# Range of the attention scores from sums and differences of key pairs

## The edit

The keys of an image are paired: position j with position 166 + j, for j from 0 to 166. GpSimd makes the sum and the difference of the two keys in each pair, and TensorE multiplies the queries with these instead of with the keys (2 x 167 = 334 columns). For scores x and y of a pair the larger is (x + y + |x - y|) / 2 and the negated smaller is (|x - y| - (x + y)) / 2. ScalarE writes |x - y| from PSUM to SBUF. VectorE adds it to the sums and keeps the row maxima, in four fused instructions, one per head; a fifth, over the four heads together, subtracts and keeps one maximum per query. A group's banks are free when these five have ended. The whole numbers are float16 instead of bfloat16, and are written once, where the attention reads them; rounding and copying of the next image are spread between the groups. The stage has no loop: its 72 groups are written out.

```diff
--- before.py
+++ after.py
@@ -41,6 +41,7 @@
 H1 = 12
 D1 = C // H1
 HG = H1 // 4
+KP = (T + 1) // 2
 E1 = 3
 LN_EPS = 1e-5
 L2_EPS = 1e-12
@@ -1159,10 +1160,10 @@
             "qa": sb("qa", [128, 24]),
             "qo": sb("qo", [128, 8]),
             "smax": sb("smax", [TP, TILES * H1]),
-            "smin": sb("smin", [TP, TILES * H1]),
-
-            "qi": sb("qk_int", [128, 4, 2 * HG, T], BF16),
-            "qk_all": sb("qk_all", [128, B, 2 * HG, T], BF16),
+            "smin": sb("smin", [TP, B * NT * HG]),
+
+            "qi": sb("qk_int", [128, 4, 2 * HG, T], F16),
+            "qk_all": sb("qk_all", [128, B, 2 * HG, T], F16),
             "v_all": sb("v_all", [TP, TILES, C], F16),
         }
         with nc.sbuf_tensor("yqk", [128, 2 * HG, B * T], F32) as yqk:
@@ -1380,55 +1381,102 @@
 
 def scores_range(nc, m, q):
 
-    P, qy, qi, smin = m["P"], q["qy"], q["qi"], q["smin"]
-    UN = 4
+    P, qy, qk, smin, smax = m["P"], q["qy"], q["qk_all"], q["smin"], q["smax"]
+    G = NT * HG
     with ExitStack() as ctx:
-        s = stage(nc, ctx, "rng", "dve i8 qi v8 all mm red")
-        i8 = ctx.enter_context(nc.sbuf_tensor("qk_i8", [128, 2 * HG, T], I8))
-        v8 = ctx.enter_context(nc.sbuf_tensor("v_i8", [TP, NT, C], I8))
-        with nc.Fori(0, B // UN) as i:
-            with nc.Block() as block:
-                @block.scalar
-                def _(act):
-
-                    for u in range(UN):
-                        if u >= 1:
-                            act.wait_ge(s["qi"], u)
-                            act.wait_ge(s["all"], 2 * u)
-                        act.activation(i8[:, :, :], q["yqk"][:, :, bass.ds(T * (UN * i + u), T)], ACT.Identity,
-                                       bias=qy[:, 2:3], scale=qy[:, 1:2]).then_inc(s["i8"], 1)
-                        act.wait_ge(s["i8"], u + 1)
-                        act.activation(qi[:, u, :, :], i8[:, :, :], ACT.Identity, bias=qy[:, 5:6]).then_inc(s["qi"], 1)
-                        act.activation(v8[:, :, :], q["yv"][:, bass.ds(NT * (UN * i + u), NT), :], ACT.Identity,
-                                       bias=qy[0:TP, 2:3], scale=qy[0:TP, 1:2]).then_inc(s["v8"], 1)
-                        act.wait_ge(s["qi"], u + 1)
-                        act.activation(q["qk_all"][:, bass.ds(UN * i + u, 1), :, :].rearrange("p a g t -> p (a g) t"),
-                                       qi[:, u, :, :], ACT.Copy).then_inc(s["all"], 1)
-                        act.wait_ge(s["v8"], u + 1)
-                        act.activation(q["v_all"][:, bass.ds(NT * (UN * i + u), NT), :], v8[:, :, :], ACT.Identity,
-                                       bias=qy[0:TP, 5:6]).then_inc(s["all"], 1)
-                    act.wait_ge(s["all"], 2 * UN)
-
-                @block.vector
-                def _(dve):
-                    for g in range(UN * NT * HG):
-                        dve.wait_ge(s["mm"], g + 1)
-                        src = P[0:TP, 4 * (g % 2):4 * (g % 2) + 4, 0:T]
-                        at = bass.ds(4 * HG * NT * UN * i + 4 * g, 4)
-                        dve.tensor_reduce(q["smax"][:, at], src, AX.X, ALU.max).then_inc(s["red"], 1)
-                        dve.tensor_reduce(smin[:, at], src, AX.X, ALU.min, negate=True).then_inc(s["red"], 1)
-                    dve.wait_ge(s["red"], 2 * UN * NT * HG)
-
-                @block.tensor
-                def _(pe):
-                    for u in range(UN):
-                        pe.wait_ge(s["qi"], u + 1)
-                        for n in range(NT * HG):
-                            g = NT * HG * u + n
-                            if g >= 2:
-                                pe.wait_ge(s["red"], 2 * (g - 1))
-                            group_scores(pe, P, qi, u, n, 4 * (g % 2)).then_inc(s["mm"], 1)
-            reset(nc, s)
+        def sb(name, shape, dt=F32):
+            return ctx.enter_context(nc.sbuf_tensor(name, shape, dt))
+
+        s = stage(nc, ctx, "rng", "dve i8 qk pair v8 v mm gap red")
+        i8 = sb("qk_i8", [128, 2 * HG, T], I8)
+        v8 = sb("v_i8", [TP, NT, C], I8)
+        pairs = sb("k_pairs", [128, 2, HG, 2, KP], F16)
+        gap = sb("score_gap", [TP, 2, 4, KP])
+        top = sb("score_top", [TP, 2, 4, KP])
+        low = sb("score_low", [TP, 2, 4, KP])
+        with nc.Block() as block:
+            @block.scalar
+            def _(act):
+                def rounded(b, k):
+
+                    act.activation(i8[:, HG * k:HG * k + HG, :], q["yqk"][:, HG * k:HG * k + HG, T * b:T * b + T],
+                                   ACT.Identity, bias=qy[:, 2:3], scale=qy[:, 1:2]).then_inc(s["i8"], 1)
+
+                def whole(b, k):
+                    act.wait_ge(s["i8"], 2 * b + k + 1)
+                    act.activation(qk[:, b, HG * k:HG * k + HG, :], i8[:, HG * k:HG * k + HG, :], ACT.Identity,
+                                   bias=qy[:, 5:6]).then_inc(s["qk"], 1)
+
+                def values(b):
+
+                    act.activation(v8[:, :, :], q["yv"][:, NT * b:NT * b + NT, :], ACT.Identity,
+                                   bias=qy[0:TP, 2:3], scale=qy[0:TP, 1:2]).then_inc(s["v8"], 1)
+                    act.wait_ge(s["v8"], b + 1)
+                    act.activation(q["v_all"][:, NT * b:NT * b + NT, :], v8[:, :, :], ACT.Identity,
+                                   bias=qy[0:TP, 5:6]).then_inc(s["v"], 1)
+
+                for k in range(2):
+                    rounded(0, k)
+                for k in range(2):
+                    whole(0, k)
+                for g in range(B * G):
+                    b, n = divmod(g, G)
+                    act.wait_ge(s["mm"], g + 1)
+                    if g >= 2:
+                        act.wait_ge(s["red"], 5 * (g - 1))
+                    act.activation(gap[:, g % 2, :, :], P[0:TP, 4 * (g % 2):4 * (g % 2) + 4, KP:2 * KP],
+                                   ACT.Abs).then_inc(s["gap"], 1)
+                    if n < 2 and b + 1 < B:
+                        act.wait_ge(s["qk"], 2 * b + n + 1)
+                        rounded(b + 1, n)
+                    if 2 <= n < 4 and b + 1 < B:
+                        whole(b + 1, n - 2)
+                    if n == 5:
+                        if b >= 1:
+                            act.wait_ge(s["v"], b)
+                        values(b)
+                act.wait_ge(s["v"], B)
+
+            @block.gpsimd
+            def _(pool):
+                for b in range(B):
+                    pool.wait_ge(s["qk"], 2 * b + 2)
+                    if b >= 2:
+                        pool.wait_ge(s["mm"], G * (b - 1))
+                    first, second = qk[:, b, HG:2 * HG, 0:KP], qk[:, b, HG:2 * HG, T - KP:T]
+                    pool.tensor_tensor(pairs[:, b % 2, :, 0, :], first, second, ALU.add).then_inc(s["pair"], 1)
+                    pool.tensor_tensor(pairs[:, b % 2, :, 1, :], first, second, ALU.subtract).then_inc(s["pair"], 1)
+
+            @block.vector
+            def _(dve):
+                for g in range(B * G):
+                    dve.wait_ge(s["gap"], g + 1)
+                    if g >= 2:
+                        dve.wait_ge(s["red"], 5 * (g - 1))
+                    sums = P[0:TP, 4 * (g % 2):4 * (g % 2) + 4, 0:KP]
+                    for r in range(4):
+                        dve.tensor_tensor_reduce(out=top[:, g % 2, r, :], in0=sums[:, r, :], in1=gap[:, g % 2, r, :],
+                                                 scale=0.5, scalar=-3.0e38, op0=ALU.add, op1=ALU.max,
+                                                 accum_out=smax[:, 4 * g + r:4 * g + r + 1]).then_inc(s["red"], 1)
+                    dve.tensor_tensor_reduce(out=low[:, g % 2, :, :], in0=gap[:, g % 2, :, :], in1=sums,
+                                             scale=0.5, scalar=-3.0e38, op0=ALU.subtract, op1=ALU.max,
+                                             accum_out=smin[:, g:g + 1]).then_inc(s["red"], 1)
+                dve.wait_ge(s["red"], 5 * B * G)
+
+            @block.tensor
+            def _(pe):
+                for g in range(B * G):
+                    b, n = divmod(g, G)
+                    t, hg = divmod(n, HG)
+                    pe.wait_ge(s["pair"], 2 * b + 2)
+                    if g >= 2:
+                        pe.wait_ge(s["red"], 5 * (g - 1))
+                    for r in range(4):
+                        rows = slice(32 * r, 32 * r + 32)
+                        mm = pe.matmul(P[0:TP, 4 * (g % 2) + r, 0:2 * KP], qk[rows, b, hg, TP * t:TP * t + TP],
+                                       pairs[rows, b % 2, hg, :, :].rearrange("p a k -> p (a k)"), start=True, stop=True)
+                    mm.then_inc(s["mm"], 1)
+        reset(nc, s)
 
         n = TILES * H1
         with nc.Block() as block:
@@ -1437,7 +1485,7 @@
                 step = Chain(dve, s["dve"])
                 step(dve.memset(q["ext"][:, :], 0.0))
                 step.wait()
-                step(dve.tensor_copy(q["ext"][0:TP, 0:n], smin[:, :]))
```

(1 more changed line is left out.)

## The computation

```python
def fq_act(x):
    qmin, qmax = (-2 ** (BITS_A - 1), 2 ** (BITS_A - 1) - 1)
    mn = jnp.minimum(x.min(), 0.0)
    mx = jnp.maximum(x.max(), 0.0)
    scale = jnp.maximum((mx - mn) / float(qmax - qmin), EPS)
    ...
y = x @ fq_weight(w_qkv).T + b_qkv
y, _ = fq_act(y)
qkv = y.reshape(B, N, 3, H, hd).transpose(2, 0, 3, 1, 4)
q, k, v = (qkv[0], qkv[1], qkv[2])
attn = jnp.einsum('bhnd,bhmd->bhnm', q, k) * attn_scale
attn, s_attn = fq_act(attn)
attn = int_log_softmax(attn, s_attn)
o = jnp.einsum('bhnm,bhmd->bhnd', attn, v)
```

## The kernel as it stood

| | us |
|---|---|
| median of the timed runs | 1803.94 |
| the timed runs | 1806.47, 1803.94, 1792.37 |
| span of the profiled execution | 1783.1 |
| VectorE busy, whole program | 1033.4 (58%) |
| ScalarE busy, whole program | 684.2 (38%) |
| TensorE matmuls busy, whole program | 952.8 (53%) |
| GpSimd busy, whole program | 51.8 (3%) |
| VectorE in the range stage, first start of the row maxima to the last | 798.1 to 1010.6 |

### Profiler output for the unedited kernel

How to read it: one execution, slowest core, us unless ns; L and a number is a source line. 1 busy time by engine, 2 the same in 40 slices (tenths; PEclk the granted TensorE clock), 3 DMA queues, 4 the chain that set the end, 5 groups by cost and what they waited for, 6 DMA issues and landing times. The chain is left out here.

```text
span 1783.1 us, 19166 instructions
## 1 busy us (share of the span) xinstructions
PE 952.8 (53%) x5772; PEld 663.3 (37%) x5772; DVE 1033.4 (58%) x2454; ACT 684.2 (38%) x1196; POOL 51.8 (3%) x64
## 2 busy tenths in 40 slices
PE   2477968877687836841111124444334444313978
PEld 2245546544333425630000023333333333213766
DVE  5354333200000025659989989999699999773211
ACT  1112222100000002334060089999699999101222
POOL 6400000000000000000000000000000000000000
PEclk9989955688888867875555555555555555555989
DMA  9200000299989510000000000000000000001520
GB/s 217 73 1 1 0 1 1 64 252 264 262 236 253 156 18 0 0 1 1 0 0 0 0 1 1 1 1 1 3 1 1 1 1 1 1 0 30 150 72 24
DMA packets 81471, 93.09 MB, mean 52 GB/s; under 512 B 5603, under 2 KB 67101, under 8 KB 81390
## 3 DMA queue, kind: packets, MB, share of 16 engines
q1 hardware_dynamic: 79726, 90.96, 19.8%
q0 software_dynamic: 1664, 1.18, 0.4%
HBM read 89.69 MB, written 2.44 MB: 52 GB/s over the span
## 5 line engine op out<-in xcount | busy, mean ns | idle before, releaser
L1507 PE MATMUL psum<-qk_int 32*111 32x333 bf16 x576 | 76.2, 518 | 468.6 <-DVE smin L1419 162.4
L1507 PEld LDWEIGHTS psum<-qk_int 32*111 32x111 bf16 x576 | 27.0, 164 | 506.3 <-issue 276.5
L1609 DVE SCALAR_TENSOR_TENSOR e<-e,qa,pw 111x333 f32<-111x333 f32 x288 | 145.3, 559 | 3.6 <-ACT e L1697 3.6
L1689 ACT ACTIVATE w<-psum,shc,qa 111x333 uint16<-111x333 f32 x252 | 137.1, 617 | 15.2 <-PE psum L1507 15.2
L1708 ACT ACTIVATE sm<-e,lsum 111x333 uint16<-111x333 f32 x288 | 141.3, 563 | 2.3
L1418 DVE TENSOR_REDUCE smax<-psum 111x1332 f32 x72 | 110.3, 1532 | 12.3 <-PE psum L1507 12.3
L1031 DVE COPY gT<-psum 128x384 f32<-128x384 f32 x32 | 16.3, 552 | 169.1 <-PE psum L1060 169.0
L1419 DVE TENSOR_REDUCE smin<-psum 111x1332 f32 x72 | 110.2, 1531 | 0.0
L1697 ACT ACTIVATE e<-r,qa 111x1332 f32<-111x1332 uint16 x72 | 101.2, 1406 | 11.8 <-DVE r L1598 11.8
L1070 PE MATMUL psum<-w2b,gT 128*32 128x192 f32 x768 | 98.0, 328 | 13.1 <-DVE gT L1031 13.1
L1742 PE MATMUL psum<-ident,sf 111*111 111x111 f16 x864 | 97.4, 302 | 9.2 <-DVE sf L1627 9.2
(11 more groups left out here) (324 smaller groups left out, 1859.2 us busy)
## 6 DMA issues: line engine op xcount, KB each, us to landing
w1b<-in_w SPq DMA_DIRECT2D x64, 576.0 KB
w2b<-in_w SPq DMA_DIRECT2D x64, 576.0 KB, 8.4
r_w<-in_W SPq DMA_DIRECT2D x16, 576.0 KB
out<-r_out SPq DMA_DIRECT2D x8, 249.8 KB
w1b<-in_b SPq DMA_DIRECT2D x64, 3.0 KB
g<-in_x,idx POOLq DMA_INDIRECT x50, 4.9
r_b<-in_B SPq DMA_DIRECT2D x8, 83.2 KB
h<-in_txt SPq DMA_DIRECT2D x4, 115.5 KB
```

The lines of the kernel that those rows point to most:

```text
L1507: mm = pe.matmul(P[0:TP, bank + r, 0:T], qi[32 * r:32 * r + 32, u, g, TP * t:TP * t + TP], qi[32 * r:32 * r + 32, u, HG + g, 0:T], start=T ...
L1609: ins = dve.scalar_tensor_tensor(out=e[:, g % 2, hh, :], in0=e[:, g % 2, hh, :], scalar=qa[0:TP, 16:17], in1=pw[:, hh, :], op0=ALU.add, op ...
L1689: ins = act.activation(w[:, g % 2, hh, :], P[0:TP, hh, 0:T], ACT.Identity, bias=shc[:, 4 * g + hh:4 * g + hh + 1], scale=qa[0:TP, 4:5])
```

## Measured

The kernel now needs 4.1% less time.

The program took 1725.13 us (median of four runs, 1715.38 to 1726.66) against 1804.39 us before on the same chip: ratio 0.9586, 95% interval 0.9536 to 0.9635, so 66 to 84 us less.

The account below looks back on a forecast made before the run. VectorE was taken to bound the range stage: 60 us less in its groups, 3 back for rounding delay, 4 for a later start, 4 less without the loop's second start, 57 less; forecast somewhat above that sum, 1753 us, range 1738 to 1786.

Parts of the forecast that it names:

- the loop's second start: Range stage: the second loop pass costs another start of about 4 us, which goes with the change.
- The direction: Whole program: faster by over 1% with chance 0.86, within 1% 0.08, slower by over 1% 0.06.
- VectorE would stay the limit: Range stage: VectorE still sets the pace, 2.1 us per group; ScalarE needs about 0.9 us for a group's absolute differences.
- the round of a group's PSUM banks: Range stage: matmul 0.53, ScalarE 0.9 and VectorE 2.1, about 3.8 us with signals, within two groups' 4.2 us.
- the attention behind it would not change: Attention after the range stage: unchanged but for the 16-bit type.
- the fixed price of the fused instruction: VectorE, range stage: 0.14 us fixed per fused instruction, so 4 x 0.31 + 0.83 = 2.1 us a group.
- the 150 us that the groups were to take: Range stage: all groups at 2.1 us each take 150 us instead of 210, 60 us less.
- its own sum: Whole program: 60 - 3 - 4 + 4 = 57 us less.
- the 0.4 us of delay per image: Range stage: rounding the values, two instructions together, may delay VectorE by some 0.4 us per image, 3 us.
- The start of the stage: Range stage: starts about 4 us later, for halves rounded apart, GpSimd's pairs and the first absolute difference.

## Review

### Why the prediction fell short

**The main cause.** VectorE set the pace of the range stage before and after, and a group (the scores of 111 queries for four heads) costs it 1.78 us instead of 2.91: it goes over 4 x 167 + 668 = 1336 elements instead of 2 x 1332 = 2664, at the same 1.04 ns each. That is 81 us over 72 groups. With the loop gone and the rounding spread as in the change, but the two plain reductions over all keys put back, a group took 2.91 us again and the stage lost only 6.2 of its 242.7 us; with the whole change it lost 74.6. Doing less work in VectorE is the cause; the straight-line code and the spread rounding are not, beyond the loop's second start, in which VectorE waited some 6 us.

**What was right.** The direction; that VectorE would stay the limit, with TensorE, ScalarE and the round of a group's PSUM banks through the three engines within its pace (VectorE was busy 128.8 of 129.7 us); that the attention behind it would not change.

**The step that failed: the fixed price of the fused instruction.** The forecast took it from the attention's fused instruction with an accumulator, 333 elements every 0.48 us, and so 0.14 us beside the elements, 2.1 us for a group. Measured are 0.25 us for 167 elements and 0.77 for 668, which leaves 0.075 us. The 0.06 us between the two belong to the scalar that the attention's instruction reads from SBUF. With that instruction in the place of the new one (the maxima left out), the four with such a scalar went to 0.31 us each, the fifth with a constant stayed at 0.77, and the group went from 1.78 to 2.02. The kernel before had rows for it, which the forecast didn't use: over 192 elements a fused instruction with such a scalar lasted 411 ns and a plain operation on two tensors 354, while with a constant, over 24 elements, it was 182 against 183. Five times 0.06 us in 72 groups are 22 us, nearly all of the distance between the 150 us that the groups were to take and the 128 that they took. The plain reductions had shown the better price: 1332 elements every 1.45 us leave about 0.07 us beside the elements.

The Trainium skill ("VectorE: DVE Perf Modes", the section on the trn2 errata with a fixed extra latency per instruction) gives a float32 addition of two tensors with N elements (N + 151) / 0.96 ns, by which one estimates 331 and 853 for 167 and 668 elements. The trace agrees within 2%, 324 and 842 ns, for the recorded duration of one; in a row they follow each other 0.07 us sooner than that.

**A second error in the same direction, from caution.** The forecast lay 6 us above its own sum (1753 against 1804 - 57 = 1747) and its range ran up to 33 us above 1753 but only 15 below, since a new instruction was thought likelier to be dearer than its nearest row. Two smaller terms erred the same way: the 0.4 us of delay per image that it expected from rounding the values, 3 us in all, came to 0.19 us seven times, 1.3 in all, and the loop's second start, put at 4 us, had cost VectorE 6.2.

**Errors the other way.** The start of the stage was forecast 4 us later and came 6.2 us later, and its end, which the forecast left unchanged, came 5.0 us later. Most of the first and all of the second are GpSimd's. Its first pair instruction began about 3 us after ScalarE had written the keys, with nothing in the trace to wait for; its next maximum over the partitions began 5.2 us after VectorE's part of it had ended, where it had needed 0.1 us before the change. With the pairs made by VectorE the first read came 6.55 us after the first rounding instead of 10.98, the wait for the maximum was 0.49 us again, and the stage was 6.2 us shorter, although VectorE's stretch, from its first read to its last, was 3.4 us longer.

The sum with the measured terms, each with its forecast in brackets: 81 us less in the groups (60), 1.3 more for the delay (3), 6.2 more at the start (4), 6.2 less for the loop's second start (4), 5.0 more at the end (none). That makes 74.7, where the trace has 74.6 and the timed runs 66 to 84. The forecast had 57 before its margin.

### What to carry to other kernels

Where one engine sets the pace, write down its cost per group as elements times rate plus a fixed price per instruction, and take the fixed price from rows whose operands are of the same kind: a scalar read from SBUF cost nearly as much again as the rest of it here. Price from start to start in a row of such instructions, and check it against a second kind of row before trusting it. Work handed to an idle engine is free only while nothing waits for it: look at the first and the last thing that engine does in the stage, since a change of its kind of work may cost microseconds there.

### What the runs showed of the hardware

- A scalar read from SBUF adds 0.06 us to a fused VectorE instruction (0.31 instead of 0.25 us for 167 elements); with a constant nothing is added (0.77 us for 668 elements with either fused instruction). Reading the accumulator out, shown as an instruction of 0.08 us, adds at most about 0.01 us to the pace, if the plain reductions are the measure (0.075 us fixed, against about 0.07).
- The duration of a VectorE record isn't its price: with the other fused instruction it rose from 0.39 us early in the stage to 0.44 near its end, while one followed the other every 0.31 us throughout.
- GpSimd pays when it turns from its maximum over the partitions to plain sums and back: 5.63 us of VectorE's waiting where it was 0.49 without sums in between. What it does in that time the trace doesn't show. The Trainium skill ("GPSIMD Engine Reference", section on instruction dispatch) says that the first call of newly loaded code costs about 6 us, without a record in the profile; the size agrees for this wait and for the first maximum of the program before the change, which already made VectorE wait 6.0 us; the turn from the maximum to the sums cost only about 3. No run here shows that code was loaded.
- A pair instruction over 501 float16 elements took GpSimd 1.04 us and VectorE 0.43, of which 0.34 counts in a row.
